# A seven-slot ring for the decay factors of a selective scan: three slots in PSUM, four in SBUF

## What was changed

The ring of decay slots has seven entries: the three PSUM banks and four slots in a new SBUF tensor `dS`. Half-state q uses slot q mod 7, and its decay waits for scan q-7. The room for `dS` comes from the input planes `ximg` and `xhalo`, which have one buffer in place of two; the load of image i waits until image i-1 has been read. A few waits of VectorE on its own earlier work are added. The order of work on each engine is the same.

```diff
+SLOTS = 4
+DEPTH = BANKS + SLOTS
...
-        ximg = sb("ximg", [P, 2, LT, COLOURS, DIM])
-        xhalo = sb("xhalo", [96, 2, 2, DIM])
+        ximg = sb("ximg", [P, LT, COLOURS, DIM])
+        xhalo = sb("xhalo", [96, 2, DIM])
...
+        dS = sb("dS", [P, SLOTS, HALF])
...
+        def decay_slot(q):
+            s = q % DEPTH
+            return dA[:, s, :] if s < BANKS else dS[:, s - BANKS, :]
...
             def load_colours(i):
-                wait(sp, "gray_ps", i - 2, 1)
+                wait(sp, "gray_ps", i - 1, 1)
...
             def load_halo(i):
-                wait(sp, "edges_ps", i - 2, 2)
+                wait(sp, "edges_ps", i - 1, 2)
...
-                wait(act, "scan", 0, q - BANKS + 1)
+                wait(act, "scan", 0, q - DEPTH + 1)
                 for e in range(2):
                     et = 2 * half + e
-                    last = act.activation(dA[:, q % BANKS, e * TOK + 1:(e + 1) * TOK], delta[:, i % 2, et, 1:],
+                    last = act.activation(decay_slot(q)[:, e * TOK + 1:(e + 1) * TOK], delta[:, i % 2, et, 1:],
                                           ACT.Exp, scale=A[:, et, n:n + 1])
...
+                starts = dS[:, :, :].rearrange("p s (t w) -> p s t w", w=TOK)[:, :, :, 0:1]
+                dve.memset(starts, 0.0).then_inc(S["rings"], 1)
...
             def h_scale(i):
                 wait(dve, "hc", i, 2)
+                wait(dve, "os_in", i - 1, 2)
...
-                dve.tensor_tensor_scan(hs[:, g % RING, part], dA[:, q % BANKS, :], BX[:, g % RING, part], 0.0,
+                dve.tensor_tensor_scan(hs[:, g % RING, part], decay_slot(q), BX[:, g % RING, part], 0.0,
                                        ALU.mult, ALU.add).then_inc(S["scan"], 1)
```

More of the change, by code:

```diff
@@ L196, in load_colours @@
             def load_colours(i):
-                wait(sp, "gray_ps", i - 2, 1)
+                wait(sp, "gray_ps", i - 1, 1)
                 for r in range(LT):
-                    sp.dma_start(ximg[:, i % 2, r, :, :], x[i, :, r * P:(r + 1) * P, :].rearrange("c q w -> q c w")
+                    sp.dma_start(ximg[:, r, :, :], x[i, :, r * P:(r + 1) * P, :].rearrange("c q w -> q c w")
                                  ).then_inc(S[f"x_in{i % 2}"], 16)
@@ L209, in load_halo @@
                     lo, hi = max(0, 1 - dj), min(DIM, DIM + 1 - dj)
-                    sp.dma_start(xhalo[dj:dj + 65:32, i % 2, :, lo:hi],
+                    sp.dma_start(xhalo[dj:dj + 65:32, :, lo:hi],
                                  x[i, :, P - 1:P + 1, lo + dj - 1:hi + dj - 1]).then_inc(S[f"halo_in{i % 2}"], 16)
@@ L721, in decay @@
                     act.wait_ge(S["a_neg"], 1)
-                    act.wait_ge(S["rings"], 1)
-                wait(act, "scan", 0, q - BANKS + 1)
+                    act.wait_ge(S["rings"], 2)
+                wait(act, "scan", 0, q - DEPTH + 1)
                 for e in range(2):
                     et = 2 * half + e
-                    last = act.activation(dA[:, q % BANKS, e * TOK + 1:(e + 1) * TOK], delta[:, i % 2, et, 1:],
+                    last = act.activation(decay_slot(q)[:, e * TOK + 1:(e + 1) * TOK], delta[:, i % 2, et, 1:],
                                           ACT.Exp, scale=A[:, et, n:n + 1])
@@ L950, in zero_halo @@
             def zero_halo():
-                dve.memset(xhalo[:, :, :, :], 0.0).then_inc(S["zeroed"], 1)
+                dve.memset(xhalo[:, :, :], 0.0).then_inc(S["zeroed"], 1)
                 dve.memset(taps_h[:, :, :], 0.0).then_inc(S["zeroed"], 1)
@@ L1080, in os_in @@
                 wait(dve, "h_f", i, 1)
+                wait(dve, "h_scale", i, 3)
                 for lt in range(LT):
@@ L1102, in x_scale @@
                 wait(dve, "x_amax", i, 2)
+                wait(dve, "os_x", i - 1, 2)
                 least_scale(i, "x_scale", 2, "x_amax", "x_t", "x_r", LEAST)
@@ L1107, in os_x @@
                 wait(dve, "x_f", i, 1)
+                wait(dve, "x_scale", i, 2)
                 for lt in range(LT):
@@ L1186, in u_scale @@
                 wait(dve, "u", i, 2)
+                wait(dve, "os_out", i - 1, 2)
                 dve.tensor_reduce(col["u_amax"], u[:, :, :], AX.X, ALU.max, apply_absolute_value=True
@@ L1194, in os_out @@
                 wait(dve, "u_f", i, 1)
+                wait(dve, "u_scale", i, 3)
                 for lt in range(LT):
@@ L1276, in b_times_dx @@
                 if i == 0:
-                    dve.wait_ge(S["rings"], 1)
+                    dve.wait_ge(S["rings"], 2)
                 dve.tensor_tensor(BX[:, g % RING, :].rearrange("p (t w) -> p t w", t=ET), dx[:, i % 2, :, :],
@@ L1506, in gray @@
                     for c in range(COLOURS):
-                        last = pe.matmul(Xb[:, r * DIM:(r + 1) * DIM], grey_i[:, c, :], ximg[:, i % 2, r, c, :],
+                        last = pe.matmul(Xb[:, r * DIM:(r + 1) * DIM], grey_i[:, c, :], ximg[:, r, c, :],
                                          start=(c == 0), stop=(c == COLOURS - 1))
@@ L1524, in edges @@
                         pe.matmul(dst, band[:, k, dj, :], gp[:, lt, dj:dj + DIM], start=(dj == 0), stop=False)
-                    last = pe.matmul(dst, halo_w[:, k, lt, :], xhalo[:, i % 2, 1 - lt, :], start=False, stop=True)
+                    last = pe.matmul(dst, halo_w[:, k, lt, :], xhalo[:, 1 - lt, :], start=False, stop=True)
                 last.then_inc(S["edges_ps"], 1)
```

## What the kernel has to compute

```
deltaA = exp(delta[..., None] * A)                      # decay
BX     = delta[..., None] * Bm[:, :, None, :] * xs[..., None]
hs[l]  = deltaA[l] * hs[l-1] + BX[l]                    # associative_scan
y      = einsum('blen,bln->ble', hs, Cm) + D * xs
```

## The kernel as it stood

| what | value |
|---|---|
| time, median of 3 (lowest to highest) | 620.84 us (614.63 to 623.12) |
| profiled execution, its time / its span | 622.32 us / 620.5 us |
| TensorE busy | 503.5 us (81%) |
| VectorE busy | 504.6 us (81%) |
| ScalarE busy | 465.0 us (75%) |
| GpSimd busy | 495.9 us (80%) |

### One profiled run, no edit

One profiled execution on the slowest core, in us unless ns is written; L12 is line 12 of the kernel. 1 busy time (PEld: TensorE's weight loads), 2 busy tenths in 40 slices (PEclk: granted clock), 3 DMA queues, 4 the chain that ended last, 5 costly groups with the idle time before them and its releaser, 6 DMA issues. The chain is left out here.

```text
span 620.5 us, 8569 instructions
## 1 busy us (share of the span) xinstructions
PE 503.5 (81%) x2856; PEld 412.7 (67%) x2856; DVE 504.6 (81%) x866; ACT 465.0 (75%) x1050; POOL 495.9 (80%) x234
## 2 busy tenths in 40 slices
PE   5777884988798979977997989897988796657867
PEld 4554773777677866876677767785777665545747
DVE  7424989799989997999799997999799978885630
ACT  1754788778987897789887887789968977576461
POOL 5201799998899889888998898988998898999800
PEclk9785998699899987999899978997999878785856
DMA  6006400610015000700062003500160004200001
GB/s 180 0 2 204 154 1 1 205 62 1 1 67 217 1 1 3 254 27 2 1 199 86 1 2 104 180 1 1 38 196 2 1 1 146 86 1 1 1 0 35
DMA packets 21871, 38.18 MB, mean 62 GB/s; under 512 B 5609, under 2 KB 15242, under 8 KB 21827
## 3 DMA queue, kind: packets, MB, share of 16 engines
q1 hardware_dynamic: 19875, 35.73, 17.5%
q10 hardware_dynamic: 1952, 1.90, 1.0%
HBM read 35.27 MB, written 2.36 MB: 61 GB/s over the span
## 5 line engine op out<-in xcount | busy, mean ns | idle before, releaser
L367 POOL TENSOR_TENSOR hs<-hs,Cb 128x1024 f32<-128x1024 f32 x128 | 298.9, 2360 | 22.5 <-DVE hs L1294 22.4
L1294 DVE TENSOR_TENSOR_SCAN hs<-dA,BX 128x512 f32<-128x512 f32 x256 | 296.7, 1207 | 21.7 <-issue 11.7
L726 ACT ACTIVATE dA<-delta,A 128x255 f32<-128x255 f32 x512 | 214.6, 464 | 32.9 <-DVE hs L1294 31.3
L356 POOL TENSOR_TENSOR BX<-dx,Bb 128x1024 f32<-128x1024 f32 x72 | 169.0, 2358 | 14.5 <-DVE hs L1294 14.5
L1462 PE MATMUL y_ps<-eye_c,hs 128*128 128x128 f32 x1024 | 141.8, 292 | 13.7 <-POOL hs L367 13.7
L1462 PEld LDWEIGHTS y_ps<-eye_c,hs 128*128 128x128 f32 x1024 | 127.1, 152 | 25.7 <-POOL hs L367 16.4
L1278 DVE TENSOR_TENSOR BX<-dx,Y 128x1024 f32<-128x1024 f32 x56 | 67.0, 1210 | 6.9 <-issue 2.5
L344 POOL TENSOR_TENSOR dx<-xs,delta 128x1024 f32<-128x1024 f32 x8 | 18.8, 2349 | 49.4 <-DVE delta L1173 49.3
L1462 PE MATMUL Y<-eye_c,bc 128*128 128x128 f32 x112 | 20.6, 306 | 27.8 <-DVE BX L1278 17.0
L1462 PEld LDWEIGHTS Y<-eye_c,bc 128*128 128x128 f32 x112 | 14.1, 152 | 34.2 <-issue 33.4
L1507 PE MATMUL Xb<-ximg,grey_i 128*128 128x256 f32 x96 | 28.4, 456 | 8.6 <-DMA ximg<-in_x_dram 5.3
(11 more groups left out here) (241 smaller groups left out, 856.2 us busy)
## 6 DMA issues: line engine op xcount, KB each, us to landing
Cb<-bc_dram SPq DMA_DIRECT2D x32, 512.0 KB, 4.3
ximg<-in_x_dram SPq DMA_DIRECT2D x16, 384.0 KB, 7.5
Bb<-bc_dram SPq DMA_DIRECT2D x8, 640.0 KB, 8.8
Bb<-bc_dram SPq DMA_DIRECT2D x8, 512.0 KB, 5.3
out_dram<-h SPq DMA_DIRECT2D x7, 256.0 KB, 7.9
Cb<-in_L_attn_W_in_dram ACTq DMA_DIRECT2D x1, 1024.0 KB, 6.4
BX<-in_L_attn_W_out_dram ACTq DMA_DIRECT2D x1, 512.0 KB, 6.8
xhalo<-in_x_dram SPq DMA_DIRECT2D x16, 6.0 KB
```

What stands on the lines that cost most here:

```text
L356: pool.tensor_tensor(BX[:, g % RING, :].rearrange("p (t w) -> p t w", t=ET), dx[:, i % 2, :, :], Bb[:, k, :].unsqueeze(1).to_broadcast([P, ...
L367: pool.tensor_tensor(part, part, Cb[:, n, :].unsqueeze(1).to_broadcast([P, ET, TOK]), ALU.mult).then_inc(S["hc_done"], 1)
L726: last = act.activation(dA[:, q % BANKS, e * TOK + 1:(e + 1) * TOK], delta[:, i % 2, et, 1:], ACT.Exp, scale=A[:, et, n:n + 1])
L1294: dve.tensor_tensor_scan(hs[:, g % RING, part], dA[:, q % BANKS, :], BX[:, g % RING, part], 0.0, ALU.mult, ALU.add).then_inc(S["scan"], 1)
```

## Timing with the edit

The kernel now needs 22.6% more time.

The changed kernel takes 759.88 us (median of 4 runs, 758.87 to 760.68) against 621.98 us before (median of 4 runs, 614.63 to 624.31); the ratio is 1.2265, 95% interval 1.2155 to 1.2374. It is about 138 us slower. The profiled execution has a span of 758.1 us.

The account below looks back on a forecast made before the run. VectorE was taken to set the pace, with GpSimd nearly full too. The 715 us lay between 640 us (light contention, mostly absorbed by idle time) and 748 us (full exclusion, 128 us more), leaning to the heavier; range 630 to 785.

Parts of the forecast that it names:

- The step that a scan and a multiply shut each other out wholly: SBUF-slot scans against GpSimd operations: full exclusion makes an image 82 us, 16 more, or 128 us over 8 images: 748 us.
- the lighter case of the contention: Each SBUF-slot scan costs GpSimd only the setup's share, 0.24 of its length: 42 us, mostly absorbed by idle time: 640 us.
- The upper case: Scans with two SBUF inputs and GpSimd operations exclude each other wholly, 128 us more: 748 us; the forecast leaned this way.
- the gain of the deeper ring: ScalarE's earlier decays win perhaps half of VectorE's idle 4.9 to 6.6 us per image: 8 x 3 = 24 us.
- The step that the single image buffer costs nothing: Input planes: one buffer should cost nothing, since the next image's planes are needed only late in the phase.

## Review

### Why the prediction was near, and where it missed

The forecast was 715 us, slower, between a sum of 640 us for a light contention and one of 748 us for a full exclusion; measured were 759.88.

**Main cause.** Four of seven decay slots lie in SBUF, so 145 scans read both inputs from SBUF and shut out GpSimd's multiplies, which read SBUF, and are shut out by them; GpSimd is busy 85 to 87% of the steady stretches. A scan with an SBUF slot took 2.382 us, with a PSUM slot in the same run 1.200 us. This is shown from two sides. With the second input of those scans taken from PSUM, 182 of them took 1.203 us and the kernel 621.66 us. With GpSimd's multiplies replaced by fills that read nothing, the same 145 scans had a median of 1.201 us and the kernel took 624.86 us (one execution). And in the trace of the changed kernel 111 of the 116 scans that began during one of GpSimd's products ended 1.08 to 1.09 us after its end.

**The step that a scan and a multiply shut each other out wholly** (16 us per image, 748 us in all) held: an image became 17.1 us longer. The sum came near partly by luck, though. It was made on GpSimd: 59.8 us of multiplies and 22 us of scans that may not overlap. In the trace GpSimd still has idle time (85 to 87% busy in the steady stretches), and VectorE is what is full (96 to 97%). What a scan loses there depends on when it comes: 29 of the 145 began while GpSimd was idle and lost nothing, 53 waited out nearly a whole multiply and took over 3.2 us, the others lie between. The mean wait, 1.182 us, happens to be nearly the scan's own length, so that both engines' sums give about the same number. And both engines pay: 171 us on VectorE and 84 on GpSimd, 1.76 us for each such scan. VectorE's 167 us of added busy time, less the 29 us by which its idle time shrank (115.9 to 86.6), are the 138.

**The step that failed: the lighter case of the contention**, 0.24 of a scan's length, 42 us, for a total of 640 us. It charged GpSimd 0.24 x 1.207 = 0.29 us for each scan and VectorE nothing; measured were 84 / 145 = 0.58 us on GpSimd and 1.18 on VectorE. It was read from the setup, where GpSimd's operations went from 597 to 681 ns beside VectorE's two-input ones. Those operations handle 128 elements per partition and take 0.35 and 0.6 us; their price was not that of a scan of 512 elements beside a multiply of 1024. Why the short operations paid so little was not isolated. The forecast, drawn towards this case, was 45 us low. The upper case alone would have been 12 us low.

**The other step that failed: the gain of the deeper ring**, 24 us, taken as half of VectorE's idle time. It is nil. With seven slots and no collision the kernel took 621.66 us, ratio 0.9987 (0.9949 to 1.0025), and over four images VectorE's idle time was 264 - 240.85 = 23.2 us, after 264 - 241.29 = 22.7. The trace of the kernel before already left little room for it. VectorE's waits there (for what; us in total, times, longest):

```profile
DVE cols L1051 <- ACT cols L495: 17.1, 6, 3.1
...
DVE delta L1173 <- ACT W L607: 11.3, 9, 6.1
...
DVE hs L1294 <- ACT dA L726: 5.4, 5, 1.9
```

Only 5.4 us of VectorE's idle time ended with a decay. ScalarE's waits for a scan did go with seven slots, from 31.3 us to 0.2, but they weren't won; ScalarE waited for TensorE's products in their place: for the edge filter 22.3 and 8.4 us, after 11.0 and 5.7, and for one bank of the convolution 9.9, after 0.8. VectorE's own waits stayed: for ScalarE's scale columns 17.9 us after 17.1, for the softplus 11.2 after 11.3. The first of these comes back with each image: VectorE waits 3.0 us for a scale that ScalarE computes only after four Gelu steps and a table load of 1.28 us. In the stretch ahead of that wait that was looked at in both kernels, ScalarE waited for TensorE's products and not for a scan, with three slots as with seven. What sets TensorE's start there was not isolated.

**The step that the single image buffer costs nothing** held: all of the change but the longer ring took 620.18 us, ratio 0.9974 (0.9934 to 1.0014). ScalarE's `Exp` into SBUF is 34 ns longer than into PSUM (495 against 461), which also didn't matter: the run with 364 of them, none of whose scans had two SBUF inputs, took as long as the kernel before.

### What to carry to other kernels

Before an operand moves from PSUM to SBUF, look at where the instruction's other tensor input lies and whether GpSimd reads SBUF at the same time. Where both are so, price every such pair as exclusive, with a loss for GpSimd beside VectorE's. How much VectorE waits depends on the order: a scan that stood alone and met a running operation of GpSimd waited 1.20 us in the mean, half of that operation, while directly behind a scan that had waited it waited 2.1 us, nearly a whole operation, in 39 of 56 cases, and nothing in the 17 in which GpSimd was idle. Blocked time is booked as busy time, so a group whose mean splits by operand (1.200 and 2.382 us for one instruction) is the sign, not a wait. And an engine's wait on its ring is worth only what reaches the engine that sets the pace: with the longer ring and no collision, 31 us of ScalarE's waits for a scan went and the time stayed.

### What the runs showed that was not expected

GpSimd's work does not set the time of the kernel before. With its multiplies replaced by fills, 279 us of its work were gone (busy 495.9 to 216.9 us), and the changed kernel took 624.86 us in one execution, no less than the kernel before. Five scans that met a product of GpSimd lost 8.3 us in that run; without them it might have taken 616.6 us, an estimate from these two numbers, 1% less than the kernel before. GpSimd at 80% looked like a second bound beside VectorE at 81%, and it was hardly one.
